# Moving the last output projection into the second batch's gates, and reordering the hand-over to the second attention

## The diff under test

- The last output projection moves from behind `down(0)` on TensorE to between the second batch's gate products: half 0 ahead of k = 2, half 1 ahead of k = 3. The gates of that batch use only the two wide halves of `st` (`k % 2`), so that `ms` is left to the projection. The normalising on ScalarE and the statistics on VectorE are interleaved accordingly.
- On ScalarE `normalise_ffn_tokens` of batches 2 and 3 moves ahead of the gates, and `normalise_down(b - 1)` from behind the third gate to behind the second.
- Masking and picking the core's own tokens of batches 0 and 1 move one batch earlier or later among the gates; those of batches 2 and 3 move to later steps of the round `b = -1`.
- The own tokens of batches 0 and 1 are normalised on VectorE and turned on TensorE behind the last gates and `down(3)` (before: ahead of k = 5 of batch 3), and their query products come behind the first two key products.
- ScalarE in the round `b = -1` takes first keys 0 and 1, then the queries, key 2, the tokens of `B + 1`, key 3, and then the last `normalise_down`; before it took the tokens, the queries, `normalise_down`, and then the keys, with `mask_own(2)` ahead of key 3.
- The second set of moments lies in a free part of `mxs`.

```diff
-MASK_IN_STEP, PICK_IN_STEP = {2: 2, 7: 3}, {4: 2, 9: 3}
+MASK_IN_STEP, PICK_IN_STEP = {6: 2, 8: 3}, {8: 2, 10: 3}
...
-        wide_of = lambda b, k: wide[(2, 0, 2, 0, 1, 0)[k]] if b == 0 else wide[k % 3]
+        wide_of = lambda b, k: wide[(2, 0, 2, 0, 1, 0)[k] if b == 0 else k % 2 if b == 1 else k % 3]
...
                 if b > 0:
-                    pe.wait_ge(ms_free, 2 * FT * b + k - 2)
+                    pe.wait_ge(ms_free, 2 * FT * b + k - (1 if b == 1 or (b == 2 and k < 2) else 2))
...
             down(0)
-            for half in range(2):
-                project_out(B - 1, half)
             for b in range(1, B):
                 for k in range(2 * FT):
                     if k == TOKENS_AT:
                         tokens(b + 1)
-                    if b == B - 1 and k == TOKENS_AT:
-                        turn_queries()
-                    if (b, k) == (1, 2):
+                    if b == 1 and k in (2, 3):
+                        project_out(B - 1, k - 2)
+                    if (b, k) == (2, 2):
                         for half in range(2):
                             pe.wait_ge(*release[half])
                     gate_up(b, k)
                 down(b)
+            turn_queries()
             pe.wait_ge(late_loaded, DMAS)
-            own_products(0)
...
                     for j in KEYS1_IN_STEP.get(s, ()) if front else ():
                         project_keys(b + 1, j)
+                    if b < 0 and s == 0:
+                        own_products(0)
...
             drain_tokens(1)
-            normalise_down(0)
-            for half in range(2):
-                normalise_last_out(half)
             for b in range(1, B):
+                if b > 1:
+                    normalise_ffn_tokens(b + 1)
                 for k in range(2 * FT):
                     if k == TOKENS_AT:
                         drain_tokens(b + 1)
-                    if b == B - 1 and k == TOKENS_AT:
-                        turn_queries()
                     gate(b, k)
                     if k == 1:
-                        normalise_ffn_tokens(b + 1)
-                    if k == 2 and b > 1:
                         normalise_down(b - 1)
-                    if b == 2 and k == 3:
+                    if b == 1 and k == 1:
+                        normalise_ffn_tokens(2)
+                    if b == 1 and k in (2, 4):
+                        normalise_last_out(k // 2 - 1)
+                    if b > 1 and k == 3:
                         act.wait_ge(late_loaded, DMAS)
-                        mask_own(0)
-                if b == 2:
-                    mask_own(1)
+                        mask_own(b - 2)
+            turn_queries()
...
-                if b < 0:
-                    normalise_ffn_tokens(B + 1)
-                    split_queries(0)
                 keys_banks = []
                 for s in range(STEPS1 + 1):
...
                     keys_banks = []
+                    if b < 0 and s == 1:
+                        split_queries(0)
...
-                    if b < 0 and s == 0:
+                    if b < 0 and s == 2:
+                        normalise_ffn_tokens(B + 1)
+                    if b < 0 and s == 3:
                         normalise_down(B - 1)
...
-            for half in range(2):
+            def last_out_moments(half):
                 dve.wait_ge(full_dve, full.next())
                 statistics(lambda i: bank[half][:, i * P:(i + 1) * P], 0, 1, 2, 3)
                 dve.wait_ge(*((down_read, 1) if half == 0 else (normed, 2 * B - 1)))
                 negated_moments(4)
             for b in range(1, B):
...
                 for k in range(2 * FT):
+                    if b == 1 and k in (2, 3):
+                        last_out_moments(k - 2)
                     gated(b, k)
-                    if b == B - 1 and k == 1:
-                        pick_own(1)
-                    if b == B - 1 and k == 2:
-                        own_tokens(0)
+                    if b > 1 and k == 4:
+                        pick_own(b - 2)
+                if b == B - 1:
+                    own_tokens(0)
                 ffn_statistics(b + 2)
```

More of the change, by code:

```diff
@@ L218, in block_program @@
         picked = cut(9216, T)
-        sets = [(mv, var, rstd), (cut(11776, 2 * TILES).rearrange("p (n k) -> p n k", k=2), cut(11792, TILES), cut(11800, TILES))]
+        spare = mxs[:, 1].rearrange("p c n -> p (c n)")
+        sets = [(mv, var, rstd), (spare[:, 0:2 * TILES].rearrange("p (n k) -> p n k", k=2), spare[:, 2 * TILES:3 * TILES],
+                                  spare[:, 3 * TILES:4 * TILES])]
         at, col = {}, 0
@@ L1428, in _, with add_down @@
                     roots_and_shifts(TILES)
-            def add_down(b, own_too=False):
+            def add_down(b):
                 roots_and_shifts(TILES)
-                if own_too:
-                    inverse_roots(B // 2)
                 pool.wait_ge(down_read, b + 1)
@@ L1449, in _ @@
             for b in (2, 3):
-                add_down(b - 1, own_too=b == B - 1)
+                add_down(b - 1)
+                if b == B - 1:
+                    inverse_roots(B // 2)
                 token_shifts(b + 2)
@@ L1788, in _ @@
                 if b == 2:
-                    pick_own(0)
                     dve.wait_ge(late_loaded, DMAS)
```

## What the kernel has to compute

```python
x = x + _layernorm(_L0_attn_ref(_layernorm(x), wq, wk, wv, wo))      # causal, 16 heads of 64, rotary
x = x + _layernorm(_L0_ffn_ref(_layernorm(x), w_gate, w_up, w_down)) # silu(gate) * up, hidden 384, int weights / 127
x = x + _layernorm(_L1_attn_ref(_layernorm(x), w_qkv, b_qkv, w_o, b_o)) # 16 heads of 8, not causal
x = x + _layernorm(_L1_ffn_ref(_layernorm(x), ...))  # attention across the batches, then 8 experts, top 2
```

## Baseline

| | us |
|---|---|
| median of 3 runs (lowest, highest) | 1518.51 (1517.66, 1525.67) |
| the profiled execution, its own time | 1519.12 |
| its span on the slowest core (core 7; the cores span 1512.6 to 1517.2) | 1517.2 |

### One profiled run, no edit

How to read it: one execution, slowest core, us unless ns; L and a number is a source line. 1 busy time by engine, 2 the same in 40 slices (tenths; PEclk the granted TensorE clock), 3 DMA queues, 4 the chain that set the end, 5 groups by cost and what they waited for, 6 DMA issues and landing times. The chain is left out here.

```text
span 1517.2 us, 27866 instructions; the slowest of 8 cores (1512.6 to 1517.2 us)
## 1 busy us (share of the span) xinstructions
PE 1347.5 (89%) x10568; PEld 795.6 (52%) x10568; DVE 1064.3 (70%) x1779; ACT 723.3 (48%) x1095; POOL 940.8 (62%) x734
## 2 busy tenths in 40 slices
PE   3699999999999999999999999999898569997396
PEld 1255555555665555665555566555565235553164
DVE  4778888888779888779888867883336575652523
ACT  1154545454445545445545444555445645665032
POOL 2178887888779888679987867998333332420000
PEclk9599999999999999999999999999998689998598
DMA  4000100010000010000010000101040000000000
GB/s 115 4 7 21 40 22 21 22 40 22 21 22 21 25 37 22 21 21 21 25 37 21 21 21 21 38 21 46 15 156 0 0 1 1 1 2 2 0 1 8
DMA packets 19973, 36.38 MB, mean 24 GB/s; under 512 B 3904, under 2 KB 13824, under 8 KB 19456
## 3 DMA queue, kind: packets, MB, share of 16 engines
q1 hardware_dynamic: 19840, 34.59, 8.2%
HBM read 33.50 MB, written 0.52 MB: 22 GB/s over the span
## 5 line engine op out<-in xcount | busy, mean ns | idle before, releaser
L1391 POOL TENSOR_TENSOR area<-area 128x640 f32<-128x640 f32 (+5 forms) x256 | 334.0, 1332 | 3.2 <-ACT area L1086 3.1
L1598 DVE TENSOR_REDUCE mxs<-ms 128x2 f32<-128x1024 f32 (+3 forms) x283 | 237.0, 866 | 75.8 <-PE ms L510 70.3
L545 PE MATMUL st<-ops 64*128 64x512 f32 (+3 forms) x2304 | 276.8, 357 | 13.5 <-ACT area L1086 9.8
L1086 ACT ACTIVATE area<-st 128x1024 f32<-128x1024 f32 (+3 forms) x256 | 197.8, 806 | 185.5 <-PE st L545 102.6
L545 PEld LDWEIGHTS st<-ops 64*128 64x128 f32 x2304 | 197.2, 185 | 136.1 <-issue 109.8
L1508 DVE TENSOR_TENSOR extra<-ms,area 128x1024 f32<-128x1024 f32 x128 | 153.7, 1221 | 68.8 <-PE ms L481 67.9
L571 PE MATMUL av<-area 128*64 128x512 f32 (+3 forms) x1024 | 198.0, 501 | 0.0
L1391 POOL TENSOR_TENSOR area<-area,p_more 128x768 f32<-128x768 f32 (+3 forms) x128 | 173.7, 1377 | 3.3 <-ACT p_more L1086 3.3
L1343 POOL TENSOR_TENSOR rstd<-var,neghalf 128x4 f32<-128x4 f32 (+3 forms) x29 | 33.8, 1164 | 197.6 <-DVE var L1525 181.5
L1006 ACT ACTIVATE ops<-area 128x1024 fp32r<-128x1024 f32 x96 | 101.5, 1057 | 107.4 <-DVE area L1508 77.4
L1598 DVE TENSOR_REDUCE mxs<-st 128x2 f32<-128x1024 f32 (+2 forms) x101 | 121.2, 1204 | 39.1 <-PE st L502 22.8
(11 more groups left out here) (202 smaller groups left out, 2357.3 us busy)
## 6 DMA issues: line engine op xcount, KB each, us to landing
area<-inverse SPq DMA_DIRECT2D x64, 256.0 KB, 3.9
area<-wmoe SPq DMA_DIRECT2D x8, 514.0 KB, 13.0
w<-wl SPq DMA_DIRECT2D x32, 128.0 KB, 2.1
w<-wl SPq DMA_DIRECT2D x32, 64.0 KB, 1.9
rows<-area SPq DMA_DIRECT2D x128, 2.0 KB
area<-late SPq DMA_DIRECT2D x1, 1622.5 KB, 8.7
x_all<-x_in SPq DMA_DIRECT2D x1, 1536.0 KB, 13.9
area<-rope SPq DMA_DIRECT2D x1, 1024.0 KB, 10.7
```

The lines of the kernel that those rows point to most:

```text
L545: last[h] = nc.tensor.matmul(st_pair[c][:, h, a - c * CH:CH], k[r], q[r, a:z], start=(kt == 0 and n == 0), stop=(n == len(products) - 1), ...
L1086: nc.scalar.activation(p0[(TILES * g + kt) % SPARE][:, :, a:z], st_pair[c][:, :, a - c * CH:CH], ACT.Exp, scale=SCALE0).then_inc(exps, 1)
L1391: done = nc.gpsimd.tensor_tensor(total[:, cols], total[:, cols], this[:, cols], ALU.add)
L1598: last = nc.vector.tensor_reduce(columns[:, c if i >= 4 else 2, :, i], source[:, :, off:off + width], AX.X, ALU.max)
```

## Measured

The kernel now needs 0.8% less time.

The changed kernel takes 1507.53 us (median of 6 runs, lowest 1506.65). The kernel before has a lowest time of 1517.1 us and a median of 1518.51 in its first three runs: about 11 us faster by either figure. The ratio is 0.992, with a 95% interval of 0.9892 to 0.9948, which would be 12 us; it takes in a run of the kernel before of 1525.67 us. In some runs here some cores of one die (0 to 3 or 4 to 7) show a slightly lower granted clock and take 7 to 10 us longer without being left out of a ratio, so the experiments are judged by the positions of instructions in their traces first, and then by the median span of the other die.

The account below looks back on a forecast made before the run. No engine was taken as full: a chain through four engines, with TensorE's idle time and then ScalarE's queue order counting. 3.6 + 8 - 4.3 - 1.5 gave about 6 us saved, hence 1512.3 us, range 1507 to 1518.

Parts of the forecast that it names:

- The gap ahead of the last projection: Second batch: two gate products fill TensorE's 4.06 us idle time before the projection; down product begins 3.6 us earlier.
- The waits of batches 2 and 3: Feed-forward: waits of 1.96 and 4.39 us and slow-clock products behind vanish, 8 us; last down product 11 to 12 us earlier.
- first step: Second batch's down product begins near 1118.4 instead of 1122.00: 3.6 us saved.
- The hand-over: Before the second attention: about 15 us of ScalarE work delays the last normalised down product; first maximum product only 4.7 us earlier.
- The stall between the first two maximum products: Second maximum product, which waited for key 3 behind a masking, follows the first at once, 7 to 7.5 us earlier.
- third term: Minus 4.3 us in the sum, up to the second maximum product, expected 7 to 7.5 us earlier.
- The 1 to 2 us for a longer low clock in the maxima: Maximum product loop: longer TensorE idling ahead runs more of it at low clock; 1 to 2 us taken back.
- The other side: Low clock through all 32 maximum products, late masks and picks delay second own queries: 1521 us; slower by over 0.5%: 0.06.

## Looking back

### Why the direction was right and the size was half of what came

The measured change is about 11 us faster (1518.51 to 1507.53 us; ratio 0.992, 0.9892 to 0.9948). The prediction was 6 us faster, 1512.3 us. Its range of 1507 to 1518 held the measured time by 0.5 us only, and it had put more chance on a change within 0.5% (0.57) than on one faster than that (0.37), which came.

The main cause of the outcome is that most of TensorE's idle time in the last three feed-forward batches (batches 1 to 3) is gone, and with it the low-clock stretches behind each wait. The last down product starts 16.8 us earlier on core 6, measured from the first down product (68.57 instead of 85.40 us): 10.3 us of it are less idle time, and 6.5 us are the same work running faster. The hand-over to the second attention gives 5.8 us of that back.

The prediction's sum was 3.6 (second batch) + 8 (batches 2 and 3) - 4.3 (given back up to the second maximum product) - 1.5 (low clock in the maxima). On core 6 the four terms measured 7.2, 9.6, -2.7 and -0.6, which is 13.5 us at TensorE's second transposition of the maxima, where the changed stretch ends.

- **The gap ahead of the last projection** was read rightly: a wait of 4.14 us on core 6 becomes 0.69 us. The prediction sized this step at 3.6 us for the second down product, and that was the term that failed. It measured 7.2 us (from 39.68 to 32.46 us behind the first down product). The projection was taken at its old length of 17.4 us, although the granted clock of that stretch stood in the profile as 0.84. With eight idle-filling matmuls ahead of it and nothing else changed, the same 128 matmuls took 14.56 instead of 17.38 us, at a granted clock of 1.00 instead of 0.86, and the second down product came 2.7 us earlier (1.5 to 2.4 us on four other cores). So some 2.7 of the 7.2 us on core 6 are clock. The rest is idle time: TensorE idles for 5.4 of the 39.7 us before, and for 1.1 of the 32.5 us after. With the projection moved alone, the 7 us were kept down to the second attention, and the median core was 6 to 7 us shorter.
- **The waits of batches 2 and 3** were named rightly, and undersized: the last down product was put 11 to 12 us earlier and came 16.8 us earlier. Of the some 5 us missing, 3.6 are the first step's; batches 2 and 3 themselves gave 9.6 us where 8 were expected. With the old order of ScalarE's two normalisings put back, the last down product came 5.0 us later (two waits of 1.94 us, and slow products behind each), and the kernel took 1510.62 us in the shorter of two runs. With the own tokens put back among the gates, it came 7.1 us later (a wait of 4.50 us, and slow products behind it), and the median span of the cores 0 to 3 was 8.0 us longer. These two don't add: batch 3 alone takes 25.4 us with the own tokens early in either order, 20.4 with only the old order, and 18.5 with neither.
- **The hand-over** was read rightly. Some 15 us of ScalarE work were expected between the last down product and the end of its normalising (measured 15.9 us, from 1155.94 to 1171.81), with GpSimd's addition and the first stacked key waiting behind it. By the prediction 6.8 us of the lead were to be given back up to the first maximum product, and 5.8 were. With the queries and the two normalisings put back ahead of the keys, the first maximum product started 2.5 us earlier and the kernel took 1504.63 us instead of 1507.53. This part of the change is a loss inside a gain.
- **The stall between the first two maximum products** went as predicted: the second one now starts 0.56 us behind the first, where it was 3.57 us. That is 3.0 us, which the prediction's third term took in. With the maskings alone put back at their old steps, the stall stays gone (0.56 us), and with the queries and normalisings alone put back it is 1.61 us. So the new order of the rest of ScalarE's queue is enough to remove it, and the late maskings alone leave 1.61 of the 3.57 us. It isn't a gain that lasts: with the old mask steps the first maximum product came 2.7 us later, the second transposition of the maxima only 0.3 us later, and the two runs took 1507.64 and 1509.79 us.
- **The 1 to 2 us for a longer low clock in the maxima** came only in part. From the first maximum product to the second transposition of the maxima the granted clock is 0.68 (0.71 before). From the second maximum product to that transposition the changed kernel takes 40.3 us, where it was 39.7, so 0.6 us are lost. That the loss is small because TensorE waits there for VectorE's reductions (0.69 us each) and for ScalarE is a reading of the timeline; no run tests it.
- **The other side**, slower by 3 us through a low clock and late masks, didn't come. The second group of own queries begins 129.0 us behind the first down product, where it began at 142.4 us.

On core 6 the lead is 13.5 us at the second transposition of the maxima, but the core had started its first down product 1.65 us later in this run, and its span is 9.1 us shorter: 13.5 - 1.65 - 9.1 leaves 2.7 us that were lost behind that point. By the same reckoning nothing is lost on core 0, and 0.9 to 1.5 us on the cores 1, 3 and 7. No run here was aimed at that, and it stays open.

The Trainium skill, in "TensorE: Matmul & The Clock Gate", section "Why this matters for your kernels", advises against idle gaps between bursts of matmuls in the middle of a kernel, since the engine then runs at the lower clock. This case's traces agree: with the wait of 4.14 us filled by matmuls and nothing else changed, the granted clock of the stretch went from 0.86 to 1.00.

### What to carry to other kernels

A wait of TensorE can be worth more than its length where the granted clock of the stretch behind it is below 1.00: here the filled wait of 4 us gave another 1.5 to 2.7 us through the projection behind it. Price that work at its full-clock duration, which a row of the same form at a granted clock of 1.00 gives. When a wait is filled, look next at what one engine's queue puts ahead of the result that others wait for; here the order of ScalarE's queue was worth 5 us at the last down product (some 3 us of the whole time) and cost 3 us in the hand-over. Test the parts of a bundled change one by one: the best kernel here was the changed one with one of its parts undone.

### What the runs showed of the hardware that was not expected

Waits of only 1.94 to 1.96 us, with a chain of full-clock products ahead of them, were followed by low-clock products: a gate product of four matmuls took 3.17 us behind such a wait and 1.88 us without it. With the old normalising order put back into the changed kernel, the wait ends at 1128.68 us on core 6, and the windows of 1 us around it show the granted clock at 1.00, then 0.58 and 0.50 (columns: stretch; length; busy us and number of instructions of PE; granted clock; DMA share; GB/s):

```profile
1127.00:1128.00 1.00, 0.00 (x0) 1.00 0.99 317
1128.00:1129.00 1.00, 0.32 (x3) 1.00 0.99 300
1129.00:1130.00 1.00, 1.00 (x8) 0.58 0.91 239
1130.00:1131.00 1.00, 1.00 (x3) 0.50 0.87 313
```

Small VectorE operations that take 0.17 us took 1.36 and 1.29 us while GpSimd was filling memory, in the timeline of the changed kernel on core 6:

```profile
1159.46 1.80 POOL L1438 MEMSET parts<- 128x2048 f32 x1
...
1159.93 1.36 DVE L1631 TENSOR_SCALAR var<-mv 128x8 f32<-128x8 f32 x1
...
1160.01 1.29 DVE L1632 TENSOR_SCALAR mv<-mv 128x8 f32<-128x8 f32 x1
```

Both end with the fill, at 1161.3 us. The 0.17 us are of the kernel before, where the same two operations came 0.3 us behind the end of the fill. The own tokens show the like: in the kernel before their two normalising operations took 2.61 us beside GpSimd's addition, and 0.60 us in the changed kernel, where GpSimd was idle. First two rows of the kernel before, then one of the changed kernel, both of core 6:

```profile
1157.72 2.34 POOL L1436 TENSOR_TENSOR x_all<-x_all,y 128x1024 f32<-128x1024 f32 x1
...
1157.79 2.61 DVE L1533 TENSOR_SCALAR area<-area,mv,rstd 128x128 f32<-128x128 f32 x2 [0.81 <-POOL rstd L1343]
```

```profile
1154.07 0.60 DVE L1534 TENSOR_SCALAR area<-area,mv,rstd 128x128 f32<-128x128 f32 x2 [0.82 <-POOL rstd L1344]
```

The Trainium skill, in "GPSIMD Engine Reference", section "Specifications", says that GpSimd shares its SBUF interfaces with VectorE, and that there is contention with VectorE's instructions that run in a 2-port performance mode or have two SBUF inputs. These rows are in keeping with it, with a factor of 4 to 8 on short operations. In which mode VectorE ran them no row shows, and no run was aimed at it.
